# Reordering steps 0 to 4 of a software-pipelined graph layer on all engines of one core

## The edit

No operation is added or removed; operations change places within the lists of TensorE, ScalarE, VectorE and GpSimd in steps 0 to 4. In the head, the counts of pairs 0 and 1 move on TensorE, the low parts of y come between the two halves of the label rows on VectorE, and the ratios come later than the reciprocals. In step 3, ScalarE rounds x ahead of two roundings of y, and seeds `alpha` ahead of the rounding of o's sums; GpSimd sums x's blocks ahead of a low part of Wo and ahead of the low parts of o's sums; one weight difference (`wd_sum` of T1) moves from GpSimd's head into step 2. In step 4 alone (`n == 1`), VectorE makes y's low part and y22's sum ahead of the first label half and of the normalised rows. The steps from 5 on keep their order. The diff, cut ("..." marks what is left out):

```diff
@@ -498,9 +498,8 @@
                         done = nc.tensor.matmul(y_bank[b][:, :], part[:, 0, c, :], w[:, c, half(b)],
                                                 start=(n == 0), stop=(n == 5))
                     done.then_inc(y_done[b], 1)
-                    if b == 0:
-                        pe.wait_ge(masks_ready, D)
-                        counted(0)
+                pe.wait_ge(masks_ready, D)
+                counted(0)
                 pe.wait_ge(ylo_ready[0], 1)
                 y_parts(0, 0, 1, 0)
...
                 pe.wait_ge(xlo0_ready, 2)
                 pe.wait_ge(ylo_ready[0], 2)
                 y_parts(1, 1, 0, 0)
+                pe.wait_ge(counts_ready, 1)
+                pe.wait_ge(masks_ready, 2 * D)
+                counted(1)
                 pe.wait_ge(ylo_ready[1], 2)
                 pe.wait_ge(out_ready, 1)
                 p_products(0, 1, False)
                 y_parts(1, 1, 0, 1)
                 scaled_part(0, 1)
-                pe.wait_ge(counts_ready, 1)
-                pe.wait_ge(masks_ready, 2 * D)
-                counted(1)
...
                 act.wait_ge(xsum_ready, 3)
                 nc.scalar.activation(x_hi[:, 2, :, :], x_f[:, 0, :, :], ACT.Copy).then_inc(xhi_ready, 1)
                 y_high(1, 0, 0)
+                weights_o(B11)
                 scale(0, 1)
-                weights_o(B11)
                 weights_o(B21)
-                y_high(1, 0, 1)
                 act.wait_ge(xsum_ready, 6)
                 nc.scalar.activation(x_hi[:, 1, 4:8, :], x_f[:, 1, 4:8, :], ACT.Copy).then_inc(xshi1_ready, 1)
+                y_high(1, 0, 1)
...
                     nc.scalar.activation(beta[:, :], vec_rows[:, 0:512], ACT.Copy).then_inc(beta_seeded, 1)
+                    x_high()
                     y_high(0, 1)
-                    x_high()
...
-                    y_high(1, 1)
                     act.wait_ge(bias_ready, 1)
                     act.wait_ge(c22_ready, 1)
                     nc.scalar.activation(gamma[:, :], bias_step[:, :], ACT.Copy).then_inc(gamma_loaded, 1)
+                    y_high(1, 1)
...
+                weights_x(T2)
+                weights_x(T1)
                 y_high(0, 0)
-                weights_x(T2)
                 act.wait_ge(p2_done, 1)
                 evict(ODD, 0, beta, c11_ready)
...
                 evict(ODD, 1, mix, c12_ready)
-                weights_x(T1)
+                weights_x(T3)
+                weights_x(T4)
                 y_high(0, 1)
-                weights_x(T3)
                 weights_d(T2, 3)
-                weights_x(T4)
...
                 scale(3, 0)
+                x_high()
                 y_high(1, 0)
                 act.wait_ge(p7_done, 2)
                 nc.scalar.activation(u3_sb[:, :], alpha[:, :], ACT.Copy).then_inc(u3_ready, 1)
-                x_high()
-                y_high(1, 1)
                 act.wait_ge(pre_ready, 1)
                 act.wait_ge(wo_ready, WBLOCKS)
                 nc.scalar.activation(n_sb[:, :], pre_n[:, :], ACT.Tanh).then_inc(tanh_ready, 1)
+                y_high(1, 1)
                 act.wait_ge(p2_done, 2)
                 act.wait_ge(rz_ready, 1)
                 evict(ODD, 0, beta, c11_ready)
-                round_sums()
                 act.wait_ge(p4_done, 2)
                 evict(EVEN, 0, alpha, c21_ready)
                 act.wait_ge(c21_ready, 2)
                 nc.scalar.activation(alpha[:, :], vec_rows[:, 0:512], ACT.Copy).then_inc(alpha_loaded, 1)
+                round_sums()
...
+
+                def r_gate():
+                    act.wait_ge(c11_ready, up(m + 1))
+                    act.wait_ge(c21_ready, up(m + 1))
...
@@ -1011,7 +1033,7 @@
                 if n >= 2:
                     act.wait_ge(yl12_ready, up(n - 1))
                 nc.scalar.activation(u2_y[:, :], y_alpha[:, :], ACT.Copy).then_inc(u2y_ready, 1)
-                if n >= 2 and has_pair(i + 1):
+                if has_pair(i + 1):
                     x_high()
...
-                if n == 1:
-
-                    x_high()
-                act.wait_ge(c11_ready, up(m + 1))
...
+                if n >= 2:
+                    r_gate()
+                z_gate()
...
+                if n == 1:
+                    r_gate()
                 act.wait_ge(p6_done, up(q + 1))
                 nc.scalar.activation(u2_sb[:, :], alpha[:, :], ACT.Copy).then_inc(u2_ready, 1)
-                act.wait_ge(pre_ready, up(m + 1))
-                act.wait_ge(mix_ready, up(m))
-                nc.scalar.activation(n_sb[:, :], pre_n[:, :], ACT.Tanh).then_inc(tanh_ready, 1)
+                if n >= 2:
+                    tanh()
...
-                act.wait_ge(y12_ready, up(n))
-                nc.scalar.activation(y_hi[:, ODD, half(1)], u2_y[:, :], ACT.Copy).then_inc(yh12_ready, 1)
-                scale(i, 0)
+                if n == 1:
+                    tanh()
+                    scale(i, 0)
+                    y12_high()
+                else:
+                    y12_high()
+                    scale(i, 0)
...
+                def count_add(k):
                     dve.wait_ge(count_done, k + 1)
                     nc.vector.tensor_scalar(counts[:, k, :, :], t_bank[:, 0:2 * D].rearrange("p (g d) -> p g d", g=2),
                                             EPS, None, ALU.add).then_inc(counts_ready, 1)
+
+                def invert(k):
                     dve.wait_ge(counts_ready, k + 1)
                     nc.vector.reciprocal(rcount[:, k, :, :], counts[:, k, :, :]).then_inc(rcount_ready, 1)
+
+                def ratios(k):
                     dve.wait_ge(rcount_ready, k + 1)
                     nc.vector.tensor_tensor(ratio[:, k, :, :], rcount[:, k, :, 0:4:2], counts[:, k, :, 1:4:2], ALU.mult)\
                         .then_inc(ratio_ready, 1)
 
...
+                def labels_first(k, g):
                     dve.wait_ge(p_done, 2 * k + g + 1)
                     if k >= 1:
                         dve.wait_ge(t_done, k)
                     nc.vector.scalar_tensor_tensor(out_rows[:, g, :], p_bank[:, 0:H], rcount[:, k, g, 1:2],
                                                    bd_rows[:, :], ALU.mult, ALU.add).then_inc(half_ready, 1)
+
+                def labels_second(k, g):
                     dve.wait_ge(half_ready, 2 * k + g + 1)
                     nc.vector.scalar_tensor_tensor(out_rows[:, g, :], p_bank[:, H:2 * H], rcount[:, k, g, 3:4],
                                                    out_rows[:, g, :], ALU.mult, ALU.add).then_inc(out_ready, 1)
...
-                make_masks(0, 16)
+                dve.wait_ge(adj_loaded[0], 16)
+                for d in range(3):
+                    nc.vector.tensor_scalar(*label_masks(0, d)).then_inc(masks_ready, 1)
                 weights_d(1)
+                nc.vector.tensor_scalar(*label_masks(0, 3)).then_inc(masks_ready, 1)
                 weights_d(2)
                 weights_d(3)
                 y_low(0, 0, 0)
+                count_add(0)
                 invert(0)
                 y_low(0, 0, 1)
+                ratios(0)
                 make_masks(1, 16)
                 y_low(0, 1, 0)
                 weights_x(B11)
                 dve.wait_ge(bd_loaded, 16)
-                sum_labels(0, 0)
+                labels_first(0, 0)
                 y_low(0, 1, 1)
+                labels_second(0, 0)
+                weights_x(B21)
+                count_add(1)
                 y_low(1, 0, 0)
-                weights_x(B21)
-                sum_labels(0, 1)
+                invert(1)
+                ratios(1)
+                labels_first(0, 1)
+                labels_second(0, 1)
                 y_low(1, 0, 1)
-                invert(1)
 
                 make_masks(2, 32)
                 dve.wait_ge(vec_loaded, 48)
@@ -1269,8 +1301,9 @@
                 nc.vector.tensor_tensor(*split_lo(o_lo[:, 0, 0:3, :], blocks[:, 1:4, :], o_hi[:, 0, 0:3, :]))\
                     .then_inc(osum_ready, 4)
                 nc.vector.tensor_tensor(*split_lo(o_lo[:, 0, 3, :], blocks[:, 0, :], o_hi[:, 0, 3, :])).then_inc(olo_ready, 1)
+                labels_first(1, 0)
                 y_low(1, 1, 1)
-                sum_labels(1, 0)
...
                         nc.vector.tensor_tensor(*split_lo(y_lo[:, g, half(b)], y_bank[b][:, :], y_hi[:, g, half(b)]))\
                             .then_inc(ylo_ready[b], 1)
 
-                def sum_labels(k, g):
+                def labels_first(k, g):
...
@@ -1373,22 +1421,24 @@
                     y_low(0, 1)
                     relu_sums()
                     weights_t(T1, 2)
-                    weights_sum(T1)
+                    for w in (T1, T3):
+                        weights_sum(w)
                     y_low(1, 0)
                     sum_labels(2, 0)
                     y_low(1, 1)
-                    for w in (T3, T2, T4):
+                    for w in (T2, T4):
                         weights_sum(w)
                     return
 
 
```

(172 more changed lines are left out.)

## What the kernel has to compute

```python
mask = (adj[None] == labels[:, None, None, None]).astype(dt)      # D = 4 labels
weight = mask / (jnp.sum(mask, axis=-1, keepdims=True) + EPS)
agg = jnp.einsum('dbmn,bnh->bmdh', weight, hid).reshape(hid.shape[0], hid.shape[1], D * H)
out = jax.nn.relu(_linear(agg, Wd, bd))
r = jax.nn.sigmoid(_linear(out, Wri, bri) + _linear(hid, Wrh, brh))
z = jax.nn.sigmoid(_linear(out, Wzi, bzi) + _linear(hid, Wzh, bzh))
n = jnp.tanh(_linear(out, Wni, bni) + r * _linear(hid, Wnh, bnh))
out = (1.0 - z) * n + z * hid
return (out - mu) / jnp.sqrt(var + LN_EPS) * gamma + beta          # mu, var over features
```

## The kernel as it stood

| | |
|---|---|
| time, median of 3 runs | 507.97 us (507.52 to 508.47) |
| span of the profiled execution | 506.2 us |
| TensorE (PE) busy | 489.2 us, 97% |
| VectorE (DVE) busy | 429.2 us, 85% |
| ScalarE (ACT) busy | 421.7 us, 83% |
| GpSimd (POOL) busy | 369.9 us, 73% |
| the chain that ended last | PE 86%, POOL 5%, DVE 5%, issue 2%, DMA 1% |

### Its profile

One profiled execution on the slowest core, in us unless ns is written; L12 is line 12 of the kernel. 1 busy time (PEld: TensorE's weight loads), 2 busy tenths in 40 slices (PEclk: granted clock), 3 DMA queues, 4 the chain that ended last, 5 costly groups with the idle time before them and its releaser, 6 DMA issues.

```text
span 506.2 us, 10651 instructions
## 1 busy us (share of the span) xinstructions
PE 489.2 (97%) x2951; PEld 444.8 (88%) x2951; DVE 429.2 (85%) x1077; ACT 421.7 (83%) x819; POOL 369.9 (73%) x369
## 2 busy tenths in 40 slices
PE   7999889999999999999999999999999999999992
PEld 3789779999999999999999999999999999999891
DVE  4899998888888898888889888888988888888867
ACT  5878788898888888888888988888888888887872
POOL 2889887777778777778877777877777787775535
PEclk9999999999999999999999999999999999999997
DMA  8310222221122221112221111222211122110111
GB/s 283 121 54 1 84 84 74 73 57 50 52 66 73 73 73 52 52 41 73 73 73 72 53 51 42 73 73 73 68 50 40 60 73 73 52 41 23 43 43 62
DMA packets 20261, 33.42 MB, mean 66 GB/s; under 512 B 2256, under 2 KB 6992, under 8 KB 20240
## 3 DMA queue, kind: packets, MB, share of 16 engines
q1 hardware_dynamic: 19872, 32.38, 19.9%
q10 hardware_dynamic: 288, 0.52, 0.3%
q0 software_dynamic: 80, 0.26, 0.1%
HBM read 24.77 MB, written 8.39 MB: 66 GB/s over the span
## 4 chain that ended last, share of the span: by engine, by line
PE 86%; POOL 5%; DVE 5%; issue 2%; DMA 1%; ACT 0%; SPq 0%; POOLq 0%; ACTq 0%; DVEq 0%
PE y_bank L412 25%; PE alpha L412 24%; PE gamma L412 12%; PE p_bank L449 11%; PE beta L412 10%; PE t_bank L457 3%; DMA adj_in<-in_adjT 1%; PE t_bank L438 1%; POOL x_lo L1787 1%; POOL wo_lo L1744 1%; DVE y_lo L1208 1%; POOL x_rows L1748 1%; DVE wd_lo L1214 0%; DVE mix L1415 0%; DVE masks L1183 0%
## 5 line engine op out<-in xcount | busy, mean ns | idle before, releaser
L449 PE MATMUL p_bank<-y_hi,masks 128*128 128x256 f32 x256 | 67.0, 284 | 1.1 <-DVE y_lo L1208 0.4
L449 PE MATMUL p_bank<-y_lo,masks 128*128 128x256 f32 x256 | 66.5, 282 | 0.0
L1853 POOL TENSOR_TENSOR x_lo<-x_f,x_hi 128x1024 fp32r<-128x1024 f32 x27 | 65.0, 2409 | 1.5 <-ACT x_hi L991 1.5
L1856 POOL TENSOR_TENSOR y_lo<-shared,y_hi 128x512 fp32r<-128x512 f32 x28 | 36.5, 1303 | 24.6 <-ACT y_hi L1041 24.6
L1842 POOL TENSOR_TENSOR var_eps<-mean_var,ln_eps 128x2 f32<-128x2 f32 x27 | 5.2, 194 | 65.5 <-DVE mean_var L1460 65.5
L449 PEld LDWEIGHTS p_bank<-y_hi,masks 128*128 128x128 f32 x256 | 48.1, 188 | 4.5 <-issue 1.6
L449 PEld LDWEIGHTS p_bank<-y_lo,masks 128*128 128x128 f32 x256 | 48.2, 188 | 1.3
L412 PE MATMUL y_bank<-wd_hi,x_hi 128*128 128x512 f32 x112 | 46.7, 417 | 1.4 <-DVE shared L1489 1.4
L983 ACT ACTIVATE p_bank<-p_bank,ratio 128x256 f32<-128x256 f32 x112 | 45.2, 447 | 0.0
L412 PE MATMUL y_bank<-wd_lo,x_hi 128*128 128x512 f32 x112 | 44.3, 396 | 0.0
L412 PE MATMUL y_bank<-wd_hi,x_lo 128*128 128x512 f32 x112 | 44.1, 394 | 0.0
(11 more groups left out here) (315 smaller groups left out, 1791.6 us busy)
## 6 DMA issues: line engine op xcount, KB each, us to landing
x_f<-in_xT SPq DMA_DIRECT2D x32, 256.0 KB, 2.6
x_rows<-in_x SPq DMA_DIRECT2D x32, 256.0 KB, 2.6
out<-shared SPq DMA_DIRECT2D x31, 256.0 KB, 2.0
adj_in<-in_adjT SPq DMA_DIRECT2D x32, 128.0 KB, 2.1
shared<-in_wgT SPq DMA_DIRECT2D x2, 576.0 KB, 6.3
shared<-in_wdT ACTq DMA_DIRECT2D x2, 256.0 KB, 5.5
vec_rows<-in_vectors SPq DMA_DIRECT2D x1, 512.0 KB, 6.6
shared<-in_wgT SPq DMA_DIRECT2D x2, 192.0 KB, 7.1
```

Source lines behind the costliest of these rows:

```text
L449: last = nc.tensor.matmul(p_bank[:, b * H:(b + 1) * H], masks[:, k % 2, g, d, :], part[:, g, d * H:(d + 1) * H], start=first, stop=(part i ...
L1853: nc.gpsimd.tensor_tensor(*split_lo(x_lo[:, k % XRING, :, :], x_f[:, k % 2, :, :], x_hi[:, k % XRING, :, :])).then_inc(xlo_ready, 1)
L1856: nc.gpsimd.tensor_tensor(*split_lo(y_lo[:, EVEN, half(1)], u3_y[:, :], y_hi[:, EVEN, half(1)]))\
```

## Forecast, written ahead of the run

TensorE was taken to bound the kernel, with idle time to win before its saturated steps. At most 2.32 us at y22, plus perhaps 0.2 us in the head, gave 2.5 us off 507.97 us: 505.5 us, within 504.2 to 507.0 us.

## Measured

New time over old: 1.0027, so close to no change.

The changed kernel took 509.23 us, median of 6 runs (507.83 to 510.45), beside 507.79 us for the kernel before (507.37 to 508.47): a ratio of 1.0027, 95% interval 1.0014 to 1.0040. It is slower by about 0.3%, where a gain of 2.5 us was forecast. The profiled execution has a span of 507.1 us, against 506.2 us.

The account below looks back on a forecast made before the run.

Parts of the forecast that it names:

- From step 5 on nothing changes: Steps from 5 on keep their order, TensorE being busy throughout 200 to 460 us, so nothing can be won there.
- The wait for alpha's seed goes: Between 60 and 70 us, seeding alpha ahead of ScalarE's rounding of o's sums should remove TensorE's 1.37 us wait.
- The wait for y22 is shortened by 2.32 us of VectorE's time: In step 4, deferred VectorE rows (1.26 us) and GpSimd's earlier z part (1.06 us) win at most 2.32 us.
- The head's small waits add perhaps 0.2 us: In the head, ahead of the steps, removing small waits was to win perhaps 0.2 us more.
- GpSimd's work comes sooner, and that is a gain: Rounding x and summing its blocks sooner brings GpSimd's z part earlier, saving up to 1.06 us of VectorE's waiting.
- The strongest way to the other side lies in step 4's deferred rows: In step 4, VectorE's deferred work holds up transposes and label products, losing over 2.5 us: 509.2 us; chance of slower 0.03.

## Afterwards

### Why the prediction was wrong

**The main cause.** The change made the kernel slower because GpSimd, now without a pause in step 2, ran beside VectorE's four label masks. These took 4.80 us in place of 0.89 us, the low part of y stood behind them, TensorE waited 3.40 us for it, and then ran for some 3.5 us at a lowered clock. What moved GpSimd there were two moves: ScalarE rounded x sooner in step 2, and one operation of GpSimd came from the head into step 2 (a difference of two blocks of Wd, the weight difference T1). With that operation put back into the head, the masks took 0.88 us and the kernel 506.63 us, 0.2% faster than the kernel before instead of 0.3% slower. With ScalarE's order of step 2 alone put back, the masks took 0.89 us, the gap was gone too, and the kernel took 507.39 us. With the two moves put alone into the kernel before, it took 512.63 us, 1% slower, with 4.79 us of masks and a gap of 3.47 us.

**"From step 5 on nothing changes": right.** The delay of TensorE was 0.94 us at step 5's transposes, and 0.9 us at the end of the span.

**"The wait for alpha's seed goes": right.** The 1.37 us wait ahead of step 4 was not in the changed kernel. There TensorE came 3.8 us late, which can hide a wait; but with the weight difference T1 back in the head and step 3's rounding of x put later (507.04 us), it came 2.0 us early and didn't wait for the seed either.

**"The wait for y22 is shortened by 2.32 us of VectorE's time": right that it goes, and near in its size.** The wait of 1.35 us was gone. But TensorE arrived late in step 4 because of the gap, so the changed kernel's trace doesn't test how much VectorE had won. In the run of 507.04 us VectorE started the y22 sum at 65.29 us in place of 67.25 us, 1.96 us sooner, and TensorE didn't wait for it; it had waited 1.25 us just before, for ScalarE.

**"The head's small waits add perhaps 0.2 us": too small.** The counts' first matmul ahead of step 2 started at 28.38 us in place of 29.28 us, and TensorE was still 0.88 us early at the last matmul ahead of the gap. So the head won about 0.9 us, which the gap hid.

**"GpSimd's work comes sooner, and that is a gain": the step that failed.** The prediction took the 1.06 us that VectorE had waited for GpSimd's z part as something to be won by starting GpSimd earlier, and it took every VectorE duration over from the kernel before. For the masks and the bias difference of step 2 these durations held only because GpSimd had been idle beside them: its idle 1.77 us was where they ran. Other durations were stretched in the kernel before already. The sum that VectorE started behind its 1.06 us wait, with both inputs in SBUF, took 1.77 us there, with a GpSimd operation of 1.28 us beside it, and 0.78 us in the changed kernel, with one of 0.46 us beside it: here VectorE won 1 us that the prediction didn't count. The Trainium skill's page "SBUF — State Buffer", section "Who interferes with whom", says that VectorE and GpSimd share a pair of ports under an exclusive lock, held for a whole instruction, so that the later one blocks rather than both slowing down; VectorE takes part in it with an operation that has two inputs in SBUF, or that runs in a two-port mode. The trace agrees: a mask of 0.28 us took 2.57 us beside a GpSimd operation of 2.40 us and 1.1 us beside ones of 1.0 to 1.1 us. Two of the stretched masks started 0.1 us behind the GpSimd operation; the first started 0.02 us ahead of it, too close to tell which came later. Which mode the masks ran in isn't shown. Operations that read a bank of PSUM (y's low parts, the label rows) kept their 0.68 and 0.47 us in either kernel, while the bias difference, with both inputs in SBUF, went from 0.68 to 1.48 us.

**The cost of the clock: a term that the prediction didn't have.** The granted clock in the changed kernel, by single microseconds (PE busy, PEld, DVE, ACT, POOL, then clock, DMA share, GB/s):

```profile
37.00:38.00 1.00, 0.00 (x0) 0.00 (x0) 1.00 (x2) 0.00 (x0) 0.92 (x2) 1.00 0.00 0
...
39.00:40.00 1.00, 1.00 (x7) 0.86 (x7) 0.93 (x4) 0.50 (x2) 0.00 (x0) 0.80 0.00 0
40.00:41.00 1.00, 1.00 (x4) 0.81 (x3) 1.00 (x3) 0.86 (x2) 0.06 (x1) 0.50 0.00 0
...
44.00:45.00 1.00, 1.00 (x8) 0.96 (x7) 0.36 (x2) 0.82 (x3) 0.00 (x0) 1.00 0.00 0
```

Behind 3.40 us without a matmul the clock fell from 2.4 GHz (1.00) to 1.2 GHz (0.50), and came back at 43 us with TensorE busy. The time lost to it is the missing clock summed from 39 to 44 us, 0.20 + 0.50 + 0.50 + 0.50 + 0.01 = 1.7 us. The Trainium skill's page "TensorE: Matmul & The Clock Gate", Part 1, has these same two levels and says that the engine's recent activity chooses between them; the trace agrees. TensorE's starts say the same. The last matmul ahead of the gap started at 35.02 us against 35.90 us, 0.88 us early; the first behind it at 38.76 us against 36.07 us, 2.69 us late; the counts that end step 2 at 46.70 us against 42.38 us, 4.32 us late. So the slow stretch cost 4.32 - 2.69 = 1.63 us. At step 5 the delay was 0.94 us, so steps 3 and 4 gave back 3.38 us. Nearly all of it lies at the three waits of the kernel before there, of 0.25, 1.37 and 1.35 us: the delay was 4.18 us ahead of the first, 3.77 us behind it, 2.05 us behind the second and 0.72 us behind the third. Between starts the three were thus worth 3.46 us, more than their idle times.

The whole balance, from starts of the same matmuls: 0.88 us won up to step 2, 0.88 + 2.69 = 3.57 us lost in the gap, 1.63 us lost to the clock, 3.38 us won back in steps 3 and 4, which leaves a loss of 0.94 us.

The lowered clock also spreads the times: of six runs, the one with a mean clock of 0.995 took 507.83 us, the two with 0.987 took 509.85 and 510.45 us. Its cost is no fixed price. Behind waits of 0.87 and 0.83 us in step 3 one profiled execution fell to 0.50 from 61 to 63 us, and another, with the same two waits and only ScalarE's order of step 2 put back, kept 1.00. With the low part of y put ahead of the masks, TensorE waited 3.07 us and then ran at 0.50 from 45 to 51 us, which cost some 3.4 us.

**"The strongest way to the other side lies in step 4's deferred rows": wrong place.** The prediction named 509.2 us, the measured time, for deferred label rows, counts and the r gate in step 4. That the number agrees is chance: TensorE had no idle time from 60 to 70 us in the changed kernel and 0.1 us from 70 to 80 us; the loss lay in step 2.

**Why not even the cleaned kernel reached 505.5 us.** With the collision of step 2 removed the gain was 1 us, not 2.5. In step 3 the masks took 3.09 us beside GpSimd's low part of x, and TensorE waited 0.87 and 0.83 us. With the rounding of x put later there, the masks took 0.89 us and those waits went, and one of 1.25 us for ScalarE came in step 4: 507.04 us. Starting GpSimd early collides with the masks, starting it late holds up step 4. Whether an order exists that avoids both wasn't tried.

### What to carry to other kernels

Before work is moved to fill an idle time of GpSimd, look at what VectorE runs in that idle time: its operations on SBUF alone (here masks of 0.28 us) may have lasted as short as they do only because GpSimd stood still. A short operation behind which TensorE's next operand stands is the dangerous one, and a list without a pause on GpSimd isn't a gain by itself when GpSimd isn't what bounds the kernel. And a gap of TensorE of some microseconds is to be priced with the slow stretch that can follow it, here 3.40 us with 1.7 us more, and 3.07 us with 3.4 us more in another order.

### What the runs showed of the hardware

- VectorE's operations that touch only SBUF lasted until the GpSimd operation beside them ended: masks of 0.28 us took 2.57 us and 1.1 us, a bias difference of 0.68 us took 1.48 us. GpSimd's operation beside the first mask wasn't longer for it: the low part of x took 2.40 us with masks beside it and 2.41 us without. In other places GpSimd's operations were the longer ones: a 128x384 difference that took 1.02 us elsewhere took 1.47 us in the kernel before, where it started 0.29 us behind a VectorE operation with both inputs in SBUF.
- The blocked time is counted as VectorE's busy time: the four masks stand in the timeline as 4.80 us of work, though they took 0.89 us with GpSimd idle. A full busy share doesn't show that an engine is working.
- "issue" as the releaser of TensorE's 3.40 us gap was a wait for VectorE. With VectorE's operation moved out of the way the gap at that place was gone.
